# Three attentions in one kernel: reciprocal sums spread by DMA, keys turned in blocks, Wo moved two slots

## The edit

- Reciprocals: no matmuls, no copy by ScalarE, no split in two words. Two DMAs per quad: one writes 4 x 128 reciprocals into one partition's row, the second copies that row to the other partitions (`sp_recip_row`, `sp_recip_spread`).
- Wo runs at slots PV + 5 and PV + 6 in place of PV + 3 and PV + 4, its addition to x and the Wo loads move along, the pipeline ends two slots later. The low word of the output moves from GpSimd to VectorE.
- Keys in l1x and l3x: split in two words first (in l1x ScalarE high, GpSimd low; in l3x ScalarE and VectorE straight from PSUM), the words interleaved in one float32 tile, turned by VectorE in 32x32 blocks and four DMAs per half (`dve_key_blocks`, `sp_keys`). Their features stand in another order, and Wq's columns are reordered on the input side to match. In l2x the keys stay with TensorE. In all three the score matmuls read the two words interleaved.
- l2x: four DMAs per quad for the probabilities in place of 16; the keys (and the mask's columns) take another order. In l1x and l3x there are still 16.
- The query sums of l1x get PSUM bank 5 and a slot of their own; TensorE's value pieces stand elsewhere in the slot; weight-load semaphores of the feed-forward parts are shared.

The core of the diff:

```diff
-        self.END = self.U + self.PV + 6
+        self.END = self.U + self.PV + 8
+        self.PT = 64 if rope else 256
-        self.turn_slots = (9, 10, 13) if rope else (9, 13)
-        self.turn_bank = 3 if rope else 5
+        self.turn_slots = (7, 10, 13) if rope else ()
+        self.key_block_slot = 10 if norm else 7
...
     def pe_scores(self, pe, u):
-        if u % 8 == 0:
-            self.wait(pe, self.turn_lo, self.XN * H + 2)
-        elif u % 4 == 0:
-            self.wait(pe, self.turn_lo, self.XN * (H + 1))
+        if u % 8 == 0 and not self.rope:
+            self.wait(pe, self.k_turned, 64 * (H + 1))
+            self.wait(pe, self.job_dve, self.NBLK * (H + 1))
+        elif u % 4 == 0 and self.rope:
+            self.wait(pe, self.turn_lo, 3 * H + t + 2)
...
-            last = three(pe, c.ps[:, lo + at:lo + end], q, [w[0:HD, at:end] for w in self.kT[H % 2]], True, True)
+            keys = self.word_parts(self.kT[H % 2][0:HD, at:end])
+            last = three(pe, c.ps[:, lo + at:lo + end], q, keys, True, True)
...
     def pe_values(self, pe, q, piece):
-            self.wait(pe, self.p_turned[q % 3], 256 * (q // 3 + 1))
-            self.wait(pe, self.recip_saved, q + 1)
+            self.wait(pe, self.p_turned[q % 3], self.PT * (q // 3 + 1))
+            self.wait(pe, self.o_made, q)
...
-    def pe_recip(self, pe, q):
-
-        self.wait(pe, self.recip_done, 3 * q + 3)
-        self.wait(pe, self.o_made, q)
-        for h in range(GROUP):
-            i = (4 * q + h) % self.UNITS
-            for part in range(2):
-                last = pe.matmul(self.c.bank(4, P, self.HD, at=h * P),
-                                 self.recip_parts[part][:, i:i + 1].to_broadcast([P, self.HD]), self.c.ident16[:],
-                                 start=part == 0, stop=part == 1)
-        last.then_inc(self.recip_made, 1)
...
     def tensor(self, pe, ln):
             if s % 4 == 0:
-                for q in self.quad_at(s, self.PV + 4):
-                    self.pe_output(pe, q, 2, s)
-                    self.pe_output(pe, q, 3, s)
-            else:
                 self.pe_value_pieces(pe, s)
+            for q in self.quad_at(s, self.PV + 6):
+                self.pe_output(pe, q, 2, s)
+                self.pe_output(pe, q, 3, s)
...
-            if s % 4 == 0:
+            if s % 4:
                 self.pe_value_pieces(pe, s)
-            for q in self.quad_at(s, self.PV - 1):
-                self.pe_recip(pe, q)
-            for q in self.quad_at(s, self.PV + 3):
+            for q in self.quad_at(s, self.PV + 5):
                 self.pe_output(pe, q, 0, s)
                 self.pe_output(pe, q, 1, s)
...
+    def act_key_high(self, act, H):
+        self.wait(act, self.k_rows, H + 1)
+        self.wait(act, self.k_blocks, H)
+        act.activation(self.key_parts(H)[0], self.key_rows[:].rearrange("p i n -> p (i n)"), ACT.Copy)\
+           .then_inc(self.k_hi, 1)
...
+    def dve_key_blocks(self, dve, H):
+        if self.norm:
+            self.wait(dve, self.k_lo, H + 1)
+        else:
+            self.wait(dve, self.job_dve, self.NBLK * H + self.KVB)
+        self.wait(dve, self.k_turned, 64 * H)
+        dve.transpose(out=self.key_blocks[:].rearrange("p j i b -> p i j b"),
+                      in_=self.key_words[H % len(self.key_words)][:].rearrange("p i (j b) -> p i j b", b=32))\
+           .then_inc(self.k_blocks, 1)
...
     def dve_output(self, dve, q):
+        scale = self.spread[q % 2][0:self.HD, :].rearrange("p (i b h) -> p h i b", i=4, h=GROUP)
         self.wait(dve, self.pv_done, q + 1)
+        self.wait(dve, self.recip_spread[q % 2], 16 * (q // 2 + 1))
         self.wait(dve, self.o_lo, q)
         dve.tensor_tensor(out, made, scale, ALU.mult).then_inc(self.o_made, 1)
+
+    def dve_output_low(self, dve, q):
+        high, low = (o[0:self.HD, :] for o in self.oT[q % 2])
+        self.wait(dve, self.o_hi, q + 1)
+        dve.tensor_tensor(low, self.o_sb[0:self.HD, :], high, ALU.subtract).then_inc(self.o_lo, 1)
...
     def sp_quad(self, sp, q):
         for i in range(4):
+            src = self.blocks[q % 2][32 * i:32 * i + 32].rearrange("a (j k) h b -> a j k (h b)", j=4)
+            cols = slice(i * P, (i + 1) * P)
+            if self.rope:
+                sp.dma_start(self.pT[q % 3][:, :, cols], src).then_inc(self.p_turned[q % 3], 16)
+                continue
             for j in range(4):
+                sp.dma_start(self.pT[q % 3][32 * j:32 * j + 32, :, cols], src[:, j]).then_inc(self.p_turned[q % 3], 16)
+
+    def sp_keys(self, sp, H):
+        n = 32 * self.KB
+        self.wait(sp, self.k_blocks, H + 1)
+        self.wait(sp, self.scored, 8 * (H - 1))
+        for i in range(4):
+            src = self.key_blocks[32 * i:32 * i + 32].rearrange("a j k b -> a j (k b)")
+            sp.dma_start(self.kT[H % 2][0:self.HD, i * n:(i + 1) * n], src).then_inc(self.k_turned, 16)
+
+    def sp_recip_row(self, sp, q):
+        cols = slice(4 * q % self.UNITS, 4 * q % self.UNITS + 4)
+        row = self.spread[q % 2][0:1, :].rearrange("p (n h) -> p n h", h=GROUP)
+        self.wait(sp, self.recip_done, q + 1)
+        self.wait(sp, self.o_made, q - 1)
+        sp.dma_start(row, self.recip[:, cols]).then_inc(self.recip_row, 16)
+
+    def sp_recip_spread(self, sp, q):
+        row = self.spread[q % 2]
+        self.wait(sp, self.recip_row, 16 * (q + 1))
+        sp.dma_start(row[1:self.HD, :], row[0:1, :].unsqueeze(1).to_broadcast([1, self.HD - 1, GROUP * P])).then_inc(self.recip_spread[q % 2], 16)
 
     def sync(self, sp, loads):
-        for q in range(self.Q):
-            self.sp_quad(sp, q)
+        for s in range(-self.LEAD, self.END):
+            if not self.rope:
+                for H in self.half_at(s, self.key_block_slot + 1):
+                    self.sp_keys(sp, H)
+            for q in self.quad_at(s, 6):
+                self.sp_quad(sp, q)
+            for q in self.quad_at(s, 8):
+                self.sp_recip_row(sp, q)
+            for q in self.quad_at(s, 9):
+                self.sp_recip_spread(sp, q)
```

More of the change, by code:

```diff
@@ L434, in pieces_at @@
         return [p for p in range(first, first + self.job_pieces[r]) if p < 4 * self.NBLK * self.H]
-    def turns_by(self, s):
-        return sum(1 for off in self.turn_slots for h in range(self.H) if 8 * h - self.LEAD + off <= s)
     def word_parts(self, v):
@@ new lines, in pe_turn @@
+    def pe_turn(self, pe, H, k):
+        c = self.c
+        self.wait(pe, self.turn_lo, 3 * H + k)
+        if k == 0:
+            self.wait(pe, self.k_rows, 2 * H + 2)
+            rows = self.key_rows[H % 2][:].rearrange("p i n -> p (i n)")
+        else:
+            self.wait(pe, self.q_rows, 2 * H + k)
+            rows = self.query_rows[k - 1][:]
+        for i in range(4):
+            last = pe.transpose(c.bank(3, P, at=i * P), rows[:, i * P:(i + 1) * P], c.ident[:])
+        last.then_inc(self.turned, 1)
@@ L509, in pe_scores, with pe_query_sums @@
+    def pe_query_sums(self, pe, H, s):
+        c = self.c
+        self.wait(pe, self.q_steps, 2 * H + 2)
+        self.wait(pe, self.x_done, (s - self.PV - 2) // 4)
+        for i in range(2 * GROUP):
+            for part in range(2):
+                last = pe.matmul(c.bank(5, 1, at=i), self.q_sq_parts[part][:, i * P:(i + 1) * P],
+                                 c.ones16[:, 0:1], start=part == 0, stop=part == 1)
+        last.then_inc(self.q_sums_made, 1)
     def pe_scores(self, pe, u):
@@ L577, in tensor @@
             if s % 4 == 0:
-                for q in self.quad_at(s, self.PV + 4):
-                    self.pe_output(pe, q, 2, s)
-                    self.pe_output(pe, q, 3, s)
-            else:
                 self.pe_value_pieces(pe, s)
+            for q in self.quad_at(s, self.PV + 6):
+                self.pe_output(pe, q, 2, s)
+                self.pe_output(pe, q, 3, s)
+            if self.norm:
+                for H in self.half_at(s, 11):
+                    self.pe_query_sums(pe, H, s)
             for k, at in enumerate(self.turn_slots):
                 for H in self.half_at(s, at):
-                    self.pe_turn(pe, H, k, s)
+                    self.pe_turn(pe, H, k)
             for p in self.pieces_at(s):
@@ L645, in act_block, with key_parts @@
             act.activation(high, made, ACT.Copy, scale=float(HD) ** -0.5).then_inc(self.job_act, 1)
-    def turn_target(self, H, k):
[L649 to L654, removed]
+    def key_parts(self, H):
+        return self.word_parts(self.key_words[H % len(self.key_words)][:].rearrange("p i n -> p (i n)"))
+    def act_key_high(self, act, H):
[3 more added lines that the diff above has]
+           .then_inc(self.k_hi, 1)
+    def turn_target(self, H, k):
+        made = self.c.bank(3)
+        if k == 0:
+            made = made.rearrange("p (k a j) -> p k j a", k=4, j=4)
+            return made, [w.rearrange("p (j k a) -> p k j a", j=4, k=4) for w in self.word_parts(self.kT[H % 2][:])]
```

(81 more changed lines are left out.)

96 lines of the change are left out of this document (35 added, 61 removed).

## The computation

```python
# l1x: 32 query heads, 8 key heads, head size 128, keys = context + latents (768)
q, k = rms_norm(q, q_norm_w), rms_norm(k, k_norm_w)
# l2x: 32 and 8 heads, head size 128, keys = context (512), rope on q and k, a mask is added
q, k = apply_rope(q, 0), apply_rope(k, 0)
# l3x: 16 and 4 heads, head size 96, keys = context + latents (768), neither norm nor rope
scores = einsum('bhgqd,bhkd->bhgqk', q, k) * scale
probs  = softmax(scores)                       # exp(s - max) / sum
out    = einsum('bhgqk,bhkd->bhgqd', probs, v)
x      = x + tanh(g) * (out.reshape(...) @ Wo)
```

## Where the time went without the edit

| | |
|---|---|
| time, median of 3 runs | 1901.1 us (1899.57 to 1902.16) |
| the profiled execution's own time | 1902.1 us |
| its span in the profile | 1900.2 us |
| TensorE busy | 1621.5 us (85%) |
| VectorE, GpSimd, ScalarE busy | 1175.9, 1176.0, 1035.2 us (62%, 62%, 54%) |
| DMA moved | 188.51 MB, 99 GB/s mean |
| l1x_pT<-l1x_prob_blocks, issues | 512 of 96.0 KB, 2.3 us to landing |
| l2x_pT<-l2x_prob_blocks, issues | 512 of 64.0 KB, 2.0 us to landing |

### Its profile

The page is one execution under the profiler, slowest core; times in us unless marked ns, Lnnn a source line. Parts: engine busy times, 40 slices in busy tenths (PEclk is TensorE's granted clock), DMA queues, the critical chain, the costliest instruction groups (busy, mean ns, idle before and its releaser), DMA issues. The chain is left out here.

```text
span 1900.2 us, 28806 instructions
## 1 busy us (share of the span) xinstructions
PE 1621.5 (85%) x10068; PEld 976.5 (51%) x10200; DVE 1175.9 (62%) x2189; ACT 1035.2 (54%) x1842; POOL 1176.0 (62%) x910
## 2 busy tenths in 40 slices
PE   2788899998989987688889999999976899998658
PEld 0466565565655553334555555555432866664323
DVE  7357667666767766384476666766644575565363
ACT  1247665766666666132276666666641476665151
POOL 6536776667677566225489888888752365665251
PEclk9898999999999989799999999999988999998879
DMA  2214544454453354420234444443341265554420
GB/s 111 105 59 104 136 84 122 105 118 110 101 135 89 78 112 98 114 114 1 95 90 127 128 114 101 111 128 93 90 89 56 67 128 119 113 111 91 100 99 23
DMA packets 245615, 188.51 MB, mean 99 GB/s; under 512 B 23472, under 2 KB 237104, under 8 KB 238304
## 3 DMA queue, kind: packets, MB, share of 16 engines
q1 hardware_dynamic: 241104, 148.40, 33.5%
q10 hardware_dynamic: 4368, 38.28, 5.8%
HBM read 76.48 MB, written 1.05 MB: 41 GB/s over the span
## 5 line engine op out<-in xcount | busy, mean ns | idle before, releaser
L917 POOL TENSOR_TENSOR l1x_probs<-l1x_exp,l1x_probs 128x768 bf16<-128x768 f32 x128 | 233.3, 1828 | 122.8 <-ACT l1x_probs L680 122.7
L672 ACT ACTIVATE l1x_exp<-psum,l1x_exp_bias,l1x_q_scale 128x768 f32<-128x768 f32 x128 | 126.9, 991 | 209.7 <-DVE l1x_exp_bias L838 209.2
L836 DVE TENSOR_REDUCE l1x_score_max<-psum 128x1 f32<-128x768 f32 x128 | 122.0, 953 | 134.5 <-PE psum L33 134.3
L917 POOL TENSOR_TENSOR l2x_probs<-l2x_exp,l2x_probs 128x512 bf16<-128x512 f32 x128 | 162.9, 1279 | 48.5 <-ACT l2x_probs L680 48.4
L31 PE MATMUL psum<-round_weights_hi,context_T_hi 128*128 128x256 bf16 (+1 forms) x640 | 174.5, 273 | 15.6 <-PEq L1483 6.1
L927 POOL TENSOR_TENSOR round_weights_lo<-round_weights,round_weights_hi 128x1024 bf16<-128x1024 f32 (+1 forms) x60 | 124.1, 2073 | 85.0 <-ACT round_weights_hi L705 84.9
L33 PE MATMUL psum<-round_weights_hi,context_T_lo 128*128 128x256 bf16 (+1 forms) x640 | 174.4, 272 | 0.0
L32 PE MATMUL psum<-round_weights_lo,context_T_hi 128*128 128x256 bf16 (+1 forms) x640 | 174.4, 272 | 0.0
L672 ACT ACTIVATE l2x_exp<-l2x_exp,l2x_exp_bias 128x512 f32<-128x512 f32 x128 | 92.2, 721 | 132.8 <-DVE l2x_exp_bias L832 132.3
L917 POOL TENSOR_TENSOR l3x_probs<-l3x_exp,l3x_probs 128x768 bf16<-128x768 f32 x64 | 115.9, 1819 | 66.6 <-ACT l3x_probs L680 66.6
L680 ACT ACTIVATE l1x_probs<-l1x_exp 128x768 bf16<-128x768 f32 x128 | 137.0, 1070 | 0.9
(11 more groups left out here) (393 smaller groups left out, 5058.3 us busy)
## 6 DMA issues: line engine op xcount, KB each, us to landing
l1x_pT<-l1x_prob_blocks SPq DMA_DIRECT2D x512, 96.0 KB, 2.3
l2x_pT<-l2x_prob_blocks SPq DMA_DIRECT2D x512, 64.0 KB, 2.0
l3x_pT<-l3x_prob_blocks SPq DMA_DIRECT2D x256, 96.0 KB, 2.3
round_weights<-l_qkv_dram ACTq DMA_DIRECT2D x12, 1536.0 KB, 6.1
l1x_wo_raw<-l_wo_dram ACTq DMA_DIRECT2D x7, 1024.0 KB, 4.8
l2x_wo_raw<-l_wo_dram ACTq DMA_DIRECT2D x7, 1024.0 KB, 5.1
round_weights<-l_qkv_dram SPq DMA_DIRECT2D x4, 1536.0 KB, 10.4
l3f_w_raw<-l_w_dram SPq DMA_DIRECT2D x6, 1024.0 KB, 13.1
```

The costliest lines, as they stand in the source:

```text
L672: act.activation(E[:], E[:] if self.rope else c.ps[:, lo:hi], ACT.Exp, bias=self.bias[:, i:i + 1], scale=scale, accum_out=self.sums[:, i:i ...
L836: dve.reduce_max(top, c.ps[:, lo:hi], AX.X).then_inc(self.max_done, 1)
L917: pool.tensor_tensor(low, self.E[u % 3][:], high, ALU.subtract).then_inc(self.p_lo, 1)
```

## Expected

TensorE was taken to set the pace in the three attentions. Work taken off it, net 40 to 45 us, plus 30 us of its idle time made about 71: 1901 - 71 = 1830 us, between 1785 and 1885.

## Measured

The kernel now needs 15.5% more time.

The changed kernel takes 2194.6 us (2193.4 to 2198.2, 4 runs) against 1901.3 us (the median of four runs, one more than in the table above): the ratio is 1.155, with a 95% interval of 1.153 to 1.157. It is slower by 293 us.

What follows compares the result with a forecast made beforehand.

Steps and rivals of the forecast that it cites:

- the forecast divided by 32 and had 13.8: Second attention: a quad takes 13.8 us today, 441 us over 32; the base for the feared growth per quad.
- TensorE sets the pace in the three attentions: Three attentions: TensorE busy 536 of 608, 410 of 441 and 226 of 244 us, so work taken off it counts.
- Wo two slots later removes the wait for the output's low word: TensorE at Wo: the later slots and low word on VectorE remove most of 40.5 us in the first attention.
- a quarter of TensorE's 121 us of idle time: Three attentions: of TensorE's 121 us idle, only a quarter, 30 us, is counted as gained, as four engines form a loop.
- the keys (forecast at 20 us): First and third attention: key transposes off TensorE, at most 0.9 us per half over 24 halves, save about 20 us.
- reading the keys as interleaved words gives 10 us back: Keys read as interleaved words: may lose some 10 us of the gain from work taken off TensorE.
- removing the eight small matmuls per quad gives 35 us: TensorE's spread of reciprocal sums: eight matmuls occupy about 0.44 us per quad, 35 us over 80 quads.
- what is added lies beside the path if the transfers keep up: Transfer queue: it waited 320.6 us for blocks in the first attention, so the added transfers cost nothing.
- six more issues per quad fit: Transfer queue, first attention: six added issues per quad fit in its 320.6 us of waiting, over half of that stage.
- ten fewer are issued, not twelve: Second attention: the prediction counted twelve fewer transfer issues.
- the read of one partition 127 times could hold up the blocks behind it: Transfer queue: strongest way to end slower, 80 + 48 us less the 71 saved, 1958 us; chance of slower 0.15.

## Looking back

### Why the prediction was wrong

The forecast was 1830 us, a gain of 71; measured were 2194.6 us, 1.155 of before. The main cause is the transfer that spreads the reciprocals, one per quad (the four heads of a group): with the eight matmuls put back in its place, TensorE's value products at their old place in the slot, and all else of the change kept, the kernel takes 1848.3 us. So the spread costs 346 us, and the rest of the change saves 53.

Why it is slow was shown by changing two things apart, the rows of the transfer and its source. As the change has it, the spread copies 2 KB from one partition to 127 others (95 in the third attention). The 127 packets pass one at a time, 0.084 us each, 11 to 12 us per quad. Read from 127 partitions instead (with other numbers than the reciprocals, for the time alone), it is still one at a time and 11.5 to 11.8 us, and the kernel takes 2071.8 us. Cut into 112 and 15 rows but read from one partition, 13 packets are in flight and each takes 1.08 us: 9.7 us, 2245.3 us in all. Both at once, 112 and 15 rows from 127 partitions, and the packets take 1.3 us, the kernel 1880.0 us. The third attention's 95 rows were several in flight from the start, and there the source alone brought the attention from 288.5 us to 230.1.

The Trainium skill has the first of the two limits (DMA: Bandwidth & Descriptors, "Why a DMA increments its semaphore by 16 and not by 1"): a DMA is split over the largest number of engines, up to 16, that divides the slowest dimension (of those above 1) of both sides, and 127 partitions is its own example for one engine. This case's trace doesn't name the engine of a packet, but agrees: 1.0 packet in flight with 127 rows, 3.9 to 4.7 with 95, which is 5 times 19. On the second limit bears the page SBUF — State Buffer of the Trainium skill ("Door 1: The DMA port swizzle"): partitions 0 to 3 reach one port of the 16, at about 27 GB/s. The runs agree: 127 packets of 2048 bytes, read from partition 0 in 9.66 us, are 26.9 GB/s.

How 11 us of one transfer, a few slots off the path, become 346 us: it stands in the one queue that also carries the probabilities, once per quad, 80 times. In the second attention a quad used to take 14.2 us (441 us over 31 steps from first to last; the forecast divided by 32 and had 13.8); with the slow spread the queue needs 17.5 us per quad, of which issuing the four transfers of probabilities behind it takes 11.8 (4.9 behind the cut spread from 127 partitions). The queue waits for blocks of the second attention 90.5 us, 46.7 of them in one wait; with the matmuls back it waits 348.8 us for them, which is what a queue beside the path looks like. In the first attention the 16 issues of a quad take 18.2 us in place of 10.7.

The two kinds of delay fall on different attentions. In the second the reciprocals themselves come late: each of the 32 scalings of the output starts 0.4 to 0.7 us after the last packet of its spread, VectorE waits 123.5 us there, and TensorE 92.1 us for turned probabilities. In the first and third the spread has mostly landed long before its use (7.7 us or more before it in 42 of 48 quads); what is late is what stands behind it in the queue, and VectorE waits 111.4 and 74.2 us for a block buffer that the queue has not yet emptied. How the 346 us divide between the two was not tried.

Point by point:

- That TensorE sets the pace in the three attentions, so that work taken off it is gained: right as long as nothing else is slower. With the spread by matmul, which keeps the changes to the keys and to Wo, the first and third attention went from 608 to 582 and from 244 to 225 us.
- That Wo two slots later removes the wait for the output's low word (40.5 us in 14 waits in the first attention), and that a quarter of TensorE's 121 us of idle time, 30 us, comes back: that wait shrank to a single one of 6.2 us in the changed kernel and of 1.4 with the matmuls back, where TensorE idles 93 us in the three stretches, 28 less than before. That part held. The whole change but the spread is worth 53 us; Wo and the keys (forecast at 20 us) were not measured apart.
- That reading the keys as interleaved words gives 10 us back: no row carried it, but the size was right. The score matmuls start 0.226 us apart in place of 0.216 (512 columns) and 0.114 in place of 0.109 (256 columns), by an estimate from these distances some 12 us over 960 and 576 of them.
- That removing the eight small matmuls per quad gives 35 us: not seen. With the spread fast (two cut transfers from 127 partitions) the second attention was 434 us, against 455 with the matmuls, but the first was 608 against 582 and the third 234 against 225; in all 1880.0, in one run, against 1848.3 us. These two kernels also differ in where the value products stand in the slot: in the first attention VectorE waits 37.3 us for them before the scaling in the former, in 26 waits, and not at all in the latter. So the 32 us are not shown to be the price of the transfers; the place alone was not tried.
- That what is added lies beside the path if the transfers keep up, and that six more issues per quad fit since the queue waited 320.6 us for blocks in the first attention: this is the step that failed. It counted issues, and did not ask how the one transfer would be divided among the DMA engines, nor what one partition can deliver. The spread took 11 to 12 us, the issues behind it 18.2 us per quad in place of 10.7, and the wait for blocks fell to 47.4 us. The count was off as well, but that is not what failed: the reciprocals add two issues per quad and the keys four to every second one, and in the second attention ten fewer are issued, not twelve.
- That the read of one partition 127 times could hold up the blocks behind it, at 2.5 us per quad of the second attention and 1 us of the others, 1958 us in all: the right transfer and the right victim, with 0.15 of chance for slower and a price set without a row to carry it. The spread takes 11 to 12 us, not a few. Against the kernel with the matmul spread it cost 3.8 us per quad of the first attention ((699.5 - 581.8) over 31), 3.0 of the second, 4.2 of the third ((288.5 - 225.0) over 15), and 69 us more outside these stretches (of the 344 us between the two profiled executions). Half of its mechanism was seen, the one partition; that 127 rows pass one at a time was not.

### What to carry to other kernels

Before a DMA is called cheap by its bytes, look at how many rows it has and from how many partitions it reads: here 254 KB took 11 us as 127 rows from one partition and 1.3 us as 112 + 15 rows from 127. A transfer that shares a queue with the main stream is on the path of that stream, even when its own result isn't needed for some slots: in the first attention the spread landed in time and still held up the blocks. And a change of many parts is worth undoing part by part: under the loss of 293 us stood a gain of 53.

### What the runs showed of the hardware that had not been expected

- A copy onto 127 partitions ran one packet at a time (127 packets of 0.084 us in 11.0 us); onto 95, 3.9 to 4.7 at a time; onto 112 and 15, ten.
- One partition delivered 127 packets of 2 KB in 9.66 us, 26.9 GB/s, with 13 of them in flight, hardly faster than one at a time (11.0 us); each packet's own time rose from 0.084 to 1.08 us.
- With 13 packets of the slow read in flight the kernel was slower than with one at a time: 2245.3 us (one run) against 2194.6.
- Issuing other transfers from the same queue took longer behind the slow spread: four issues 11.8 us, against 4.9 behind the fast one.
- Score matmuls that read the two bf16 words of a key interleaved start 0.226 us apart in the median, against 0.216 with each word in a tile of its own. Two starts each, from the kernel before and from the changed one:

```profile
423.38 0.38 PE L31 MATMUL psum<-l1x_kT_hi,l1x_qT_hi 128*128 128x512 bf16 x1
423.60 0.38 PE L32 MATMUL psum<-l1x_kT_lo,l1x_qT_hi 128*128 128x512 bf16 x1
```

```profile
1311.02 0.39 PE L31 MATMUL psum<-l2x_kT,l2x_qT_hi 128*128 128x512 bf16 x1
1311.25 0.39 PE L32 MATMUL psum<-l2x_kT,l2x_qT_hi 128*128 128x512 bf16 x1
```

- TensorE's granted clock fell where it stood and waited: in the mean of the attentions to 0.88 to 0.92, against 0.95 to 0.99 before. The changed kernel's timeline of TensorE shows one such place, a wait of 5.67 us, and longer matmuls after it; the windows 401 to 403 and 403 to 405 us read a granted clock of 0.50, the lower of the two levels, 1.2 GHz:

```profile
396.24 0.27 PE L33 MATMUL psum<-round_weights_hi,context_T_lo 128*128 128x256 bf16 x1
402.19 0.40 PE L31 MATMUL psum<-round_weights_hi,context_T_hi 128*128 128x256 bf16 x1 [5.67 <-DVE l1x_qT_lo L786]
402.37 0.42 PE L32 MATMUL psum<-round_weights_lo,context_T_hi 128*128 128x256 bf16 x1
```

```profile
401.00:403.00 2.00, 0.81 (x4) 0.58 (x5) 1.55 (x2) 2.00 (x3) 0.00 (x0) 0.50 0.01 4
```

A matmul of the same shape takes 0.42 in place of 0.27 us there. Over the three attentions TensorE was busy 42 us longer than in the kernel before, with 666 matmuls fewer; some 12 us of that can be the interleaved keys. Part of the loss is therefore matmuls at the lower clock; how much was not measured.
